# A first run of idle TensorE products seven long in place of five, in an 8-core graph-attention and expert kernel

### What is the reference?

```python
def gnn(h, adj, W, a, ln_g, ln_b, W1, b1, W2, b2, W3, b3, k=64):
    Wh = h @ W                                         # 128 features
    Whc = Wh.reshape(B, C, k, Fd)                      # chunks of 64 positions
    e = leaky(squeeze(Whc @ a), 0.2)
    blocks = ...                                       # the diagonal 64x64 blocks of adj
    scores = softmax(blocks * e[..., :, None])
    out = einsum('bcij,bcjf->bcif', scores, Whc)
    y = leaky(out @ W1 + b1, 0.01)
    y = leaky(y @ W2 + b2, 0.01)
    z = y @ W3 + b3 + out
    return layernorm(z) * ln_g + ln_b

def ffn(x, Wr, br, W1, b1, g1, ..., Wo, bo):           # 8 experts, 128 wide
    w = softmax(mean(x, axis=0) @ Wr + br)
    h = relu(bn(einsum('bfd,edh->bfeh', x, W1) + b1))
    h = relu(bn(einsum('bfeh,ehk->bfek', h, W2) + b2))
    y = einsum('bfeh,ehd->bfed', h, Wo) + bo
    return einsum('bfed,fe->bfd', y, w)

x = x + gnn(layernorm(x), adj, ...)                    # x: 8 x 2048 x 128
x = x + ffn(layernorm(x), ...)
```

### Which lines change?

The first entry of TensorE's list becomes `warm.7`. The stage function is untouched: it issues the same idle product seven times in place of five. Every other engine's list is as it was.

```diff
 PE_ORDER = order("""
-    warm.5 wprep fx_turn.0 warm.4 fdot.0 warm.8 fx_turn.1 warm.10 turn.0 fdot.1 wprep2 fx_turn.2 mix.0 fdot.2 mlp1.0
+    warm.7 wprep fx_turn.0 warm.4 fdot.0 warm.8 fx_turn.1 warm.10 turn.0 fdot.1 wprep2 fx_turn.2 mix.0 fdot.2 mlp1.0
```

### What does the profiler show before the change?

The page is one execution under the profiler, slowest core; times in us unless marked ns, Lnnn a source line. Parts: engine busy times, 40 slices in busy tenths (PEclk is TensorE's granted clock), DMA queues, the critical chain, the costliest instruction groups (busy, mean ns, idle before and its releaser), DMA issues.

```text
span 134.2 us, 1818 instructions; the slowest of 8 cores (130.8 to 134.2 us)
## 1 busy us (share of the span) xinstructions
PE 128.0 (95%) x531; PEld 66.9 (50%) x532; DVE 83.9 (63%) x285; ACT 82.3 (61%) x184; POOL 27.2 (20%) x33
## 2 busy tenths in 40 slices
PE   5899999899999999999999999999999999999990
PEld 1674694396466444444356634374354444444430
DVE  1938599999899979759917361089685440073242
ACT  3114845837547889678886887256784661875440
POOL 3033826002403074060032300003300000300030
PEclk9999999999999999999999999999999999999998
DMA  4999400000000000000001100000001000020002
GB/s 108 229 287 312 142 0 7 0 0 0 0 0 0 0 2 5 0 0 0 0 0 40 43 0 0 0 0 2 0 5 73 2 5 0 0 78 0 0 0 78
DMA packets 2041, 4.76 MB, mean 35 GB/s; under 512 B 232, under 2 KB 488, under 8 KB 2032
## 3 DMA queue, kind: packets, MB, share of 16 engines
q1 hardware_dynamic: 2016, 4.64, 11.5%
q10 hardware_dynamic: 16, 0.02, 0.1%
HBM read 3.61 MB, written 1.05 MB: 35 GB/s over the span
## 4 chain that ended last, share of the span: by engine, by line
PE 85%; DVE 9%; DMA 2%; issue 1%; POOL 1%; DVEq 0%
PE Y L489 21%; PE Z L480 21%; PE Y L361 6%; PE Z L466 6%; PE Z L467 5%; PE Z L470 5%; PE F L392 2%; PE F L409 2%; DMA packed<-in_pack_dram 2%; PE F L356 2%; PE F L404 2%; PE F L445 1%; PE F L350 1%; PE F L416 1%; PE F L440 1%
## 5 line engine op out<-in xcount | busy, mean ns | idle before, releaser
L480 PE MATMUL Z<-h,e 128*128 128x512 f32 x64 | 32.6, 595 | 0.0
L489 PE MATMUL Y<-h,eo 128*128 128x512 f32 x64 | 31.7, 598 | 0.0
L595 ACT ACTIVATE h_relu<-Z,t_col,s_col 128x512 f32<-128x512 f32 x32 | 24.3, 772 | 7.8 <-PE Z L480 6.5
L588 ACT ACTIVATE h<-Z,t_col,s1u_col 128x512 f32<-128x512 f32 x32 | 24.2, 772 | 6.7 <-PE Z L470 6.7
L809 DVE TENSOR_TENSOR h<-h_relu,route 128x512 f32<-128x512 f32 x32 | 21.1, 687 | 9.8 <-ACT h_relu L595 6.5
L480 PEld LDWEIGHTS Z<-h,e 128*128 128x128 f32 x64 | 11.8, 190 | 8.6 <-issue 6.2
L489 PEld LDWEIGHTS Y<-h,eo 128*128 128x128 f32 x64 | 11.4, 190 | 9.1 <-issue 6.5
L361 PE MATMUL Y<-steady 128*128 128x512 bf16 x36 | 12.5, 499 | 1.5 <-DVE steady L792 1.5
L852 POOL TENSOR_TENSOR residual<-residual,y_bias 128x512 f32<-128x512 f32 x4 | 5.1, 1268 | 36.0 <-ACT residual L550 36.0
L466 PE MATMUL Z<-x_hi,e_hi 128*128 128x512 f16 x32 | 12.2, 382 | 0.0
L467 PE MATMUL Z<-x_hi,e_lo 128*128 128x512 f16 x32 | 12.1, 379 | 0.0
(11 more groups left out here) (161 smaller groups left out, 188.6 us busy)
## 6 DMA issues: line engine op xcount, KB each, us to landing
tok_in<-in_tok_dram SPq DMA_DIRECT2D x3, 384.0 KB, 9.2
out_dram<-out_sb SPq DMA_DIRECT2D x4, 256.0 KB, 2.0
e1t<-in_e1t_dram SPq DMA_DIRECT2D x1, 512.0 KB, 7.2
e<-in_e_dram SPq DMA_DIRECT2D x1, 512.0 KB, 8.5
eo<-in_eo_dram SPq DMA_DIRECT2D x1, 512.0 KB, 10.8
packed<-in_pack_dram SPq DMA_DIRECT2D x1, 265.0 KB, 4.7
tok_in<-in_tok_dram SPq DMA_DIRECT2D x1, 256.0 KB, 3.0
packed<-in_pack_dram SPq DMA_DIRECT2D x1, 168.5 KB, 2.7
```

The source lines that it names most:

```text
L480: pe.matmul(Z2[:, i % 2, :], e2[:, e, :], h1[d][:, :], start=True, stop=True).then_inc(s.z2_done, 1)
L489: pe.matmul(Y[:, :], eo[:, e, :], h2[d][:, :], start=(e == 0), stop=(e == NE - 1)).then_inc(s.y_done, 1)
L588: act.activation(h1[d][:, :], Z1[:, i % 2, :], ACT.Relu, bias=t_col[:, 0, e:e + 1], scale=s1u_col[:, e:e + 1]).then_inc(s.h1_ready, 1)
L595: act.activation(h2_relu[i % RELU_DEPTH][:, :], Z2[:, i % 2, :], ACT.Relu, bias=t_col[:, 1, e:e + 1], scale=s_col[:, 1, e:e + 1]).then_inc ...
```

### How long did it take before?

| | before |
|---|---|
| median of 3 runs | 135.9 us (135.53 to 136.29) |
| profiled execution, its record beside the timed runs | span of its slowest core, core 6: 134.2 us; the page gives no separate time of its own |
| spans of its 8 cores | 130.8 to 134.2 us |
| TensorE products busy | 128.0 us (95%) |
| VectorE busy | 83.9 us (63%) |
| ScalarE busy | 82.3 us (61%) |
| GpSimd busy | 27.2 us (20%) |
| idle products, L361, of core 6 | 36 recorded, 12.5 us, mean 499 ns |

### Faster or slower?

Faster: a run takes 1.7% less time than it did.

| | before | after |
|---|---|---|
| median | 136.06 us (135.53 to 136.29, 4 runs) | 133.61 us (133.44 to 133.97, 4 runs) |
| ratio | 1 | 0.983 (0.980 to 0.987) |
| profiled execution: span of its slowest core | 134.2 us (core 6) | 131.6 us (core 3), timed at 133.44 us |
| spans of the 8 cores | 130.8 to 134.2 us | 130.8 to 131.6 us |
| TensorE products busy | 128.0 us | 125.8 us |

The change takes 2.45 us (1.8%) off. The comparisons from which the ratios in this document come leave out runs over 1.5% above the fastest of their kernel, so in the experiments, where most runs of the kernel before are that far above its fastest, the medians of all runs stand beside them. The first view of the trace after gives every core's span and mean granted clock; it answers to the earlier trace rows.

What follows compares the result with a forecast made beforehand. TensorE was taken to be bound at the start by its clock and its ordered list. 135.9 less 2.4 plus 0.3 gave 133.8 us, 8 times in 10 between 133.0 and 136.3 us.

Steps and rivals of the forecast that it cites:

- What bounded the start: At the start TensorE is bound by its clock and ordered list; late rise costs core 6 2.86 us at turn.0.
- The idle stretch keeps the clock low: TensorE's 0.62 us idle before the first weight product likeliest keeps late cores' clock low; filled, they rise as early as core 0.
- The push: Two more slow idle products end near 4.6 us; first weight product starts about 4.4 us, pushed some 0.3 us where weights land earlier.
- The return: At the kernel's end, late cores rising early give back 2.4 us, core 6's 134.2 against core 0's 131.8 us.
- The other side: Clock goes by something else, such as thin dot products behind the second idle run; some core stays late, 136.2 us.
- The sum of 133.8 us: Whole kernel: 135.9 us less 2.4, plus 0.3 for the cores pushed back.

### Why was the prediction right?

The main cause: between its idle products and the first weight product TensorE stood idle for 0.28 to 0.62 us, and with two more idle products in that stretch its clock rose early on all eight cores traced (the next run of eight idle products took 1.89 us on each, against 3.57 us on three of the eight before). The gain came from this clock, on the cores that had been the slowest, and from nothing else that the runs show. In the kernel before, 35% of the core spans (51 of 144) were 133.3 us or more, called late here. On the three late cores of its traced execution TensorE ran its early products at the 1.2 GHz level up to about 13 us (eight idle products in 3.57 us, where cores that rose early took 1.89 us). The time of the kernel is that of its slowest core of eight, and with a third of the cores late a run without any is rare: 2 of 18, at 133.85 and 134.25 us, against 135.58 to 136.57 us for the rest. With seven products none of 32 core spans was over 132.2 us, and the kernel took 133.61 us in place of 136.06.

Point by point:

- **What bounded the start.** Said: TensorE's ordered list and its clock, read from the pitch of equal products on an early and a late core. It held: TensorE's instructions in the same busy 3.40 us were 20 on an early core and 10 on a late one.
- **The idle stretch keeps the clock low.** It was forecast as the likeliest reason, from one late core with 0.62 us idle ahead of the first weight product; the trace of before couldn't show it, as an early core had 0.61 us there and two late ones 0.32 and 0.34 us. The runs do. With seven idle products ahead and two taken out of the next run, so that none was added, the kernel took 133.25 us. With the same five started 0.65 us later, so that they reached the weight product, it took 133.3 to 133.7 us in three runs of four, and 136.09 us in the fourth, in which one core was late. With the two added behind the weight products it took 136.51 us, and with the weight product held back across an idle TensorE 136.34 us, against 136.01 us.
- **The push.** Said: two products at the slow level end near 4.6 us, and the first weight product starts at about 4.4 us. It held: the seven ended at 4.62 us, and it started at 4.41 or 4.42 us on five of the eight cores and at 4.56 to 4.81 us on the others, after 4.04 to 4.39 us before. The cost, put at 0.3 us, has no clean measurement against the kernel before: without a late core that kernel took 133.85 and 134.25 us, no less than the changed one. Against the kernel that has the two products moved instead of added, the difference of the medians is 133.61 - 133.25 = 0.36 us, with overlapping ranges; that is the price of two later products and not of this push.
- **The return.** Said: 2.4 us, the difference between a late and an early core. The slowest span fell by 2.6 us (134.2 to 131.6). turn.0, TensorE's first product on the softmax's result in group 0, came 2.99 us earlier. At the second product of the small network 2.57 us were left: after the change the chain of waits runs over VectorE and ScalarE there (scores, softmax, statistics), and TensorE stood idle ahead of that product for 0.97 us in place of 0.65 us.
- **The other side.** Said: the clock might go by something else, such as the thin dot products behind the second run of idle products (the four), and some cores would go on rising late. None did in 4 runs. Whether those dot products had a part in the late rise is not shown: they were in every kernel that was run. On the three late cores traced before, the clock was still slow in them (eight in 1.71 us, against 0.95 to 0.98 us), and it then stayed slow through the run of eight behind them.

The sum of 133.8 us is 0.2 us above the 133.61 us measured; that is within the spread of the runs. The closeness is in part luck: it adds 0.3 us that no run measured, and the net gain was 2.45 us where the sum has 2.1 us.

The page "TensorE: Matmul & The Clock Gate" of the Trainium skill says, in "Part 1: The HAM clock gate", that the slow level is the default, that activity releases it, and that what watches the activity isn't restarted by a kernel, so that the moment of the rise varies. The trace agrees that it varies: cores that all began their idle products at 1.45 us rose at different moments, after the change from about the first weight product at 4.41 us (core 0, 0.33 us for what takes 0.42 to 0.45 us at the slow level) to inside the second idle run, between 6.40 and 7.95 us (core 3).
That section of the Trainium skill gives the variation as 500 ns to either side, from run to run. Here the cores of one execution lay over 4 us apart before the change (risen by 8 us on five of them, not before 12.6 us on three), and the measurement decides.
The same section of the Trainium skill puts the penalty of the ramp below 1% of a typical kernel's span. Here a late rise cost 2.6 of 134.2 us, 1.9% of the slowest core's span, and the measurement decides.

What stays open is why a given core is late. The idle stretch makes late cores frequent, but its length doesn't pick them: before the change a core with 0.32 us was late and one with 0.61 us early, and with the two products added behind the weight products a core with 1.08 us still rose before its run of eight. No run varied the stretch alone in fine steps, and none took the dot products away.

### What carries over to other kernels?

Where idle products are to bring TensorE's clock up, let them run without a break up to the first real product: how many there are matters less than that no idle stretch lies behind them (five that ended at the weight product did nearly what seven did, and five that ended 0.3 to 0.6 us short left a third of the cores slow). Put them ahead of the wait, not behind it, and take the count from the later stages: here that gave 133.25 us in place of 133.61 us, by four runs each whose ranges overlap. Look at the spans of all cores first: a kernel that is timed by its slowest of eight cores pays nearly every time (16 runs of 18 here) for an event that strikes one core in three.

### What did the runs show of the hardware?

- The granted clock in the profile stood at 1.00 in a stretch in which TensorE ran at the pitch of the 1.2 GHz level (3.40 us busy, 10 instructions against 20). The level shows in the pitch of equal products: 0.43 us against 0.22 us for 128x512 bf16 (two more products in a run add 0.86 us at the slow level, 3.17 less 2.31 us, and 0.43 us at the fast one, 2.32 less 1.89 us).
- With an idle stretch of 0.28 to 0.62 us ahead of the first weight product, in a list otherwise busy from 1.45 us on, a third of the core spans were late; on the three such cores traced the clock rose between 12.6 and 14 us, where the others rose before 8 us. With the stretch closed and 0.65 us more idleness ahead of the first product, 1 core span of 32 was late.
- The late cores form a group of their own: in 144 core spans none lies between 132.7 and 133.3 us. With eleven products ahead of the dot products and the stretch left in, core spans from 132.0 to 132.9 us became common (29 of 80, against 20 of 144); the one traced at 132.6 us rose in its second idle run.
